# Graph convolution with layer norm: U^T on 64 partitions instead of 128, and a later load of x for batch 0

**Trace summary.** The page is one execution under the profiler, slowest core; times in us unless marked ns, Lnnn a source line. Parts: engine busy times, 40 slices in busy tenths (PEclk is TensorE's granted clock), DMA queues, the critical chain, the costliest instruction groups (busy, mean ns, idle before and its releaser), DMA issues.

```text
span 468.1 us, 7545 instructions
## 1 busy us (share of the span) xinstructions
PE 387.9 (83%) x2128; PEld 192.5 (41%) x2128; DVE 401.2 (86%) x1158; ACT 262.7 (56%) x1027; POOL 0.7 (0%) x6
## 2 busy tenths in 40 slices
PE   3945986998798997988888997988888997988980
PEld 1943532554334542443434542553334542443420
DVE  1798799899998999989998989898998999986264
ACT  2956531553638636674648635674648636674733
POOL 0000000000000000000000000000000000000000
PEclk9999899999899999998999998999999999999995
DMA  7999899997998899999999899998999899981011
GB/s 267 412 400 396 318 351 404 350 379 255 409 397 339 293 389 406 348 356 321 368 381 336 315 402 366 356 376 324 398 374 341 304 402 407 341 318 47 0 46 45
DMA packets 58071, 152.54 MB, mean 326 GB/s; under 512 B 6576, under 2 KB 12720, under 8 KB 57904
## 3 DMA queue, kind: packets, MB, share of 16 engines
q1 hardware_dynamic: 55728, 144.20, 81.4%
q10 hardware_dynamic: 2304, 7.87, 4.9%
HBM read 147.85 MB, written 4.19 MB: 325 GB/s over the span
## 4 chain that ended last, share of the span: by engine, by line
DVE 45%; PE 24%; DMA 19%; issue 5%; ACT 4%; SPq 1%; ACTq 0%; DVEq 0%
DMA L<-in_adj_t_dram 19%; DVE K L301 17%; DVE K L308 16%; PE acc L252 14%; PE psM L239 9%; DVE xz L353 5%; ACT low L459 2%; DVE xz L358 2%; DVE xs L345 1%; PE psY L262 1%; ACT psY L476 1%; DVE nwt L317 1%; DVE inv L314 1%; ACT psY L502 1%; DVE deg L333 1%
## 5 line engine op out<-in xcount | busy, mean ns | idle before, releaser
L252 PE MATMUL acc<-K,xs 128*64 128x512 f32 x640 | 186.0, 609 | 11.4 <-issue 9.8
L301 DVE TENSOR_TENSOR K<-K,L 128x1024 f32<-128x1024 f32 (+4 forms) x192 | 174.2, 908 | 21.0 <-DMA L<-in_adj_t_dram 20.3
L308 DVE SCALAR_TENSOR_TENSOR K<-K,A 128x1024 f32<-128x1024 f32 (+4 forms) x192 | 173.3, 906 | 0.0
L459 ACT ACTIVATE low<-psM 128x512 f32<-128x512 f32 x192 | 112.9, 596 | 67.0 <-PE psM L239 64.3
L252 PE MATMUL acc<-low,xs 128*64 128x512 f32 x384 | 126.1, 625 | 26.4 <-DVE xs L345 26.4
L239 PE MATMUL psM<-ident,K 128*128 128x128 f32 x960 | 125.3, 280 | 20.9 <-DVE K L308 19.4
L239 PEld LDWEIGHTS psM<-ident,K 128*128 128x128 f32 x960 | 105.1, 142 | 84.7 <-DVE K L308 47.1
L459 ACT ACTIVATE K<-psM 128x128 f32<-128x128 f32 (+2 forms) x96 | 35.8, 381 | 94.0 <-PE psM L239 93.8
L252 PEld LDWEIGHTS acc<-K,xs 128*64 128x64 f32 x640 | 48.3, 138 | 71.4 <-issue 69.0
L252 PEld LDWEIGHTS acc<-low,xs 128*64 128x64 f32 x384 | 32.5, 141 | 87.8 <-issue 52.8
L488 ACT ACTIVATE xz<-xz,shift,rstd 128x64 f32<-128x64 f32 x96 | 41.6, 433 | 0.0
(11 more groups left out here) (40 smaller groups left out, 141.7 us busy)
## 6 DMA issues: line engine op xcount, KB each, us to landing
K<-in_adj_dram SPq DMA_DIRECT2D x40, 448.0 KB, 6.0
L<-in_adj_t_dram SPq DMA_DIRECT2D x40, 448.0 KB, 5.9
K<-in_adj_dram SPq DMA_DIRECT2D x32, 512.0 KB, 5.9
L<-in_adj_t_dram SPq DMA_DIRECT2D x32, 512.0 KB, 4.5
K<-in_adj_dram SPq DMA_DIRECT2D x40, 384.0 KB, 5.7
L<-in_adj_t_dram SPq DMA_DIRECT2D x40, 384.0 KB, 5.7
K<-in_adj_dram SPq DMA_DIRECT2D x40, 320.0 KB, 6.3
L<-in_adj_t_dram SPq DMA_DIRECT2D x40, 320.0 KB, 5.9
```

The costliest lines, as they stand in the source:

```text
L252: last = nc.tensor.matmul(acc[h * C:(h + 1) * C, m * SQ:(m + 1) * SQ], xs[:, I * S + r, :], moving(I, 2 * m + h, r), start=(I == 0 and r = ...
L301: nc.vector.tensor_tensor(row_piece(p), row_piece(p), ring_piece(b * NP + p), ALU.add).then_inc(sum_done, 1)
L308: nc.vector.scalar_tensor_tensor(row_piece(p), row_piece(p), 1.0, a_piece(p), ALU.mult, ALU.mult, accum_out=part[:, t, k:k + 1]).then_inc( ...
L459: nc.scalar.activation(to, psM[:, g % S, 0:n * P], ACT.Copy, accum_out=part[:, J * S + c, 2 + I:3 + I]).then_inc(k_low, 1)
```

**Timings so far.**

| what | value |
|---|---|
| time, median of 3 runs | 470.17 us (467.11 to 473.38) |
| the profiled execution: its time | 469.86 us |
| the profiled execution: its span | 468.1 us |
| VectorE (DVE) busy | 401.2 us, 86% |
| TensorE (PE) busy | 387.9 us, 83% |
| ScalarE (ACT) busy | 262.7 us, 56% |
| products, one pass of 512 columns (L252) | 609 ns mean |
| outer products, one pass, into acc / psM (L228) | 1004 / 961 ns mean |
| DMA over the span | 152.54 MB, 326 GB/s |
| chain that ended last | DVE 45%, PE 24%, DMA 19%, issue 5%, ACT 4% |

**Computes.**

```python
Ws = 0.5 * (W + jnp.swapaxes(W, -1, -2))
A = jax.nn.sigmoid(U @ U.T)          # the same for all batches
K = Ws * A[None, :, :]
deg = jnp.maximum(K.sum(axis=-1), EPS)
d = jax.lax.rsqrt(deg)
K = K * d[:, :, None] * d[:, None, :]
x = _layernorm(x + w_scale * jnp.einsum('bnm,bmc->bnc', K, x), axis=-1)
```

**Patch.** U^T is stored in two copies on 64 partitions (512 KB) instead of four copies on 128 (1024 KB), the outer products take turns on two row groups instead of four, and ScalarE issues the load of x for batch 0 after the sigmoid of chunk 20 instead of chunk 4.

```diff
--- before.py
+++ after.py
@@ -17,6 +17,7 @@
     B = x.shape[0]
     P = 128
     R = 16
+    UG = 2
     N = u_t.shape[1]
     C = x.shape[2] * P // N
     NT = N // P
@@ -106,7 +107,7 @@
         a_at = [sum(NT - i for i in range(t)) * P for t in range(NT + 1)]
         A = sb("A", [P, a_at[NT]])
         L = sb("L", [P, RING])
-        UT = low[2, 1][:, :, :].rearrange("p r q -> p (r q)")
+        UT = low[2, 1][0:2 * R * UG, :, :].rearrange("p r q -> p (r q)")
         xz = sb("xz", [P, 3, NT, C])
         xs = sb("xs", [P, NT, C])
         yT = sb("yT", [P, 2, SQ])
@@ -222,7 +223,7 @@
         def _(pe):
             def outer(k):
                 t, q0, n = OUTER[k]
-                g = k % S
+                g = k % UG
                 if k >= NB:
                     pe.wait_ge(a_ready, k - NB + 1)
                 nc.tensor.matmul(outer_bank[k % NB][:, 0:n], UT[32 * g:32 * g + R, t * P:(t + 1) * P],
@@ -520,7 +521,7 @@
             act.dma_start(wsc[:, :], w_scale.partition_broadcast(P)).then_inc(s_in, 16)
             for k in range(NO):
                 sigmoid(k)
-                if k == S:
+                if k == 20:
                     load_x(0)
             act.wait_ge(part_zero, 1)
             for b in range(B):
@@ -595,8 +596,8 @@
     u = _np.asarray(inputs["L0_gnn_U"])
     b, n, c = x.shape
     p = 128
-    u_t = _np.zeros((p, n), u.dtype)
-    for g in range(4):
+    u_t = _np.zeros((64, n), u.dtype)
+    for g in range(2):
         u_t[32 * g:32 * g + u.shape[1]] = u.T
     wide = 8
     cuts = []
```

**Effect.** The kernel now needs 1.8% more time.

The change makes the kernel slower: 479.49 us median of 6 runs (476.90 to 481.32) against 471.00 us median of 6 for the kernel before (467.11 to 476.11) beside it. The ratio is 1.0182, 95% interval 1.0141 to 1.0223, so the loss is about 8.5 us and lies between 6.6 and 10.5 us. The profiled execution took 477.88 us, with a span of 476.1 us, 8.0 us over the span before.

A forecast was written before the change was run, and what follows sets the result against it. The prediction took TensorE's in-order outer products to bound the opening, starting the transposes 7 us later; with 2 us recovered and the earlier start not counted twice, +5 us gave 475 us, range 469 to 480.

The forecast's parts named there:

- The round of two takes as long as the round of four: In the opening on TensorE, two outer products of 512 columns on two row groups take 1.87 us, as four did.
- The way to no loss: Two row groups stream twice as fast as four, outer products end before 31 us, and the time is 469 us.
- How long the outer products take: TensorE's 40 outer products in the opening: 20 rounds x 1.87 us x 0.85, about 31.8 us, ending near 38.5 us.
- The start: Half of U^T is 0.52 MB less to load, 1.2 us at 422 GB/s, so TensorE starts near 6.5 us.
- The delay of the transposes: Batch 0's transposes, behind the last outer product on TensorE, start 7 us later than before.
- The first square root: On ScalarE behind eight mirrored chunks, before at 38.21 us; VectorE now waits for it until about 45 us.
- The slack: Before the change, some 6 us lie between the outer products' end (about 25 us) and the first transposes (31.4 us).
- What is made good: After the opening, 2 of the 7 us are recovered; VectorE is busy 55.1 of 60 us, so little is caught up.
- The load of x: Loading x of batch 0 later, near 25 us, costs nothing, as it is first used at about 42 us.
- A for the pieces: Pieces in the opening are not held up by A: TensorE's 1.9 ns a column is less than VectorE needs.

**Why the loss came, and which steps of the prediction held.**

**The main cause.** With two row groups two outer products take the 1.71 us in which four row groups did four. The last outer product therefore ends at 39.9 us instead of 25.1 us, and TensorE, which works in order, starts the transposes of batch 0 at 40.6 us instead of 31.4 us. VectorE needs their sums for the first degrees and stands still for 6.6 and 4.0 us. With the row groups alone changed (k % 2 for k % 4, loads untouched) the kernel took 480.26 us against 471.97. With four groups, and A complete at 26.7 us as before, but the transposes held back to 40.7 us by 14 us of added TensorE work, it took 480.32 us. So it is the lateness of the transposes that costs, not that of A and not a load. Nor does the clock of the later stages explain it: the mean granted clock of the two profiled executions is 0.974 before and 0.972 after.

**The round of two takes as long as the round of four.** The prediction said so, and it held: two outer products of 512 columns in two row groups take as long as four in four, as their passes of 512 columns last 1,052 ns in the median after and 1,056 ns before. The way to no loss that the prediction named, two groups streaming twice as fast as four, didn't come. The Trainium skill, page "TensorE: Matmul & The Clock Gate", section "Part 3: Packing small matmuls — row/col tiling", says that matmuls in different row groups run at the same time and start within a few ns of each other. This trace agrees for the first round: before, the first passes of two outer products start at 7.65 and those of the other two at 7.66 us.

**How long the outer products take.** The prediction took 1.87 us for a round and scaled it by the mean width, 0.85 of 512 columns: 31.8 us for 20 rounds. They took 32.8 us, from 7.07 to 39.85 us. Two errors nearly cancelled, and that is luck. A full product takes 1.71 us behind another one, and 1.87 us only in the first round; with 1.71 us the mean width gives 29.1 us. The mean width is wrong as well, since the row groups don't share the columns evenly. Nor do they wait for each other after each pair: in the kernel after, a pass of 512 columns into psM, the banks of products 12 to 15 (counted from 0), starts at 16.20 us, ahead of a pass of product 10 into psY at 16.61 us. Each group works through its own products, and the one with the most columns sets the time:

| kernel | most columns in one row group | at 1.71 us per 512 | measured |
|---|---|---|---|
| two groups, the change | 9,728 | 32.5 us | 32.8 us |
| two groups, columns of each row tile cut evenly | 8,875 | 29.6 us | 30.0 us |
| three groups | 6,272 | 20.9 us | 21.3 us |
| four groups, before | 4,864 | 16.2 us | 17.5 us |

With four groups ScalarE, which empties the banks, is busy without a break from 10 to 26 us, and the outer products also wait for it. With the columns cut evenly the transposes came 2.9 us earlier and the time was 476.16 us against 471.70, so the loss went down from 8.5 to about 5.3 us.

**The start.** The prediction let half of the load of U^T bring 1.2 us, its bytes over the full DMA rate. The first matmul came 0.58 us earlier (7.65 to 7.07 us), as the transfer still took 6.3 us from issue to landing, against 6.9 us. The full rate of 422 GB/s isn't there that early: from 4 to 7 us the DMA moved 213 to 230 GB/s in the kernel before, pieces asked for right behind U^T included. The saving by bytes was counted twice too high.

**The delay of the transposes.** The prediction had 7 us; it was 9.2 us. Of the difference 0.6 us is the start and 1.0 us the outer products. Another 0.8 us is a term that the prediction put at nothing: the transposes also wait until the sigmoids of the last outer products are done, from 39.85 to 40.61 us.

**The first square root.** The prediction let VectorE wait for it until about 45 us; its reciprocal came at 48.66 us, 10.2 us later than before (38.51 us), and so did the first use of d, the scaling of x (42.0 to 52.2 us). That is one more microsecond than the transposes were late. The first 42 transposes took 7.71 us against 6.26 us, since they ran at 421 ns each for 6.0 us after their start, against 2.7 us before (see the last section). Where this lasted 2.1 us only, with the transposes held back by added work, the reciprocal came 6.9 us after the first transpose instead of 8.1 us.

**The slack.** The prediction read 6 us of free time between the last outer product and the first transpose. That held: with three row groups the outer products ended at 28.7 instead of 25.1 us, and the kernel took 470.68 us against 471.97, no difference.

**What is made good.** The prediction let 2 of 7 us be recovered and kept 5. A batch scales x four times, once for each block of rows. The profiled executions show a lag of 10.2 us at the first scaling, 6.9 us at the second and 8.0 us at the end of the span. The dip to 6.9 us comes for the larger part from a low clock in that execution of the kernel before (47.8 to 51.2 us), which held up its second square root. The kernel with three row groups takes the same time as the kernel before within the interval, and its trace records no low clock between 35 and 72 us. Against it the change is 9.8 us behind at the first scaling, 8.3 us at the fourth and 8.1 us at the end. These are its first and fourth scaling:

```profile
42.41 0.42 DVE L345 TENSOR_TENSOR xs<-xz,d 128x256 f32<-128x256 f32 x1
...
78.39 0.42 DVE L345 TENSOR_TENSOR xs<-xz,d 128x256 f32<-128x256 f32 x1
```

So about 1.5 us come back, out of gaps that VectorE had in the next stage, and the rest stays: behind that it is busy 55.1 of 60 us. The recovery of 2 us was near that. The failed step is the size of the delay that enters: 7 us in the prediction, about 10 us measured, made up of the four terms above. So 475 us was forecast and 479.49 us measured.

**The load of x.** Forecast as free, and it is: alone, the later load took 472.24 us against 471.97. In the changed kernel it was asked for at 26.24 us and took 6.5 us, and x was first used at 52.2 us.

**A for the pieces.** Forecast as no hindrance, and VectorE's first multiplications by A (13.15 and 15.72 us after the change) show no idle time before them.

**What to carry to other kernels.**

A preparation that one engine does in order ahead of the main loop has a free length, up to the moment at which that engine's first work of the loop could start; find that moment in the timeline, and count a microsecond beyond it as lost, less the gaps that the bottleneck engine already had in the next stage. Add what stands between the two, here the last sigmoids. For matmuls with few rows, the number of row groups in use sets the rate, so add up the columns that each group gets and go by the largest sum, not by the mean width. A small load at the head of a full queue returns less than its bytes divided by the peak rate.

**What the runs showed of the hardware that was not expected.**

The outer products ran at the lower of TensorE's two rates for the whole opening, although the granted clock in the windows reads 1.00. Transposes of the kernel before, one line in two stretches, in the view of one source line (ns min/median/max, first and last start us); first from 31.4 to 34.0 us, then from 34.4 to 37 us:

```profile
L239 PE MATMUL psM<-ident,K x13: 331/421/446, 31.4 to 34.0; 128*128 128x128 f32 x13
...
L239 PE MATMUL psM<-ident,K x25: 272/273/299, 34.2 to 36.8; 128*128 128x128 f32 x25
```

The kernel after, from 40.6 to 46.4 us and from 46.9 to 48.1 us:

```profile
L240 PE MATMUL psM<-ident,K x28: 394/421/445, 40.6 to 46.4; 128*128 128x128 f32 x28
...
L240 PE MATMUL psM<-ident,K x13: 272/272/273, 46.7 to 48.0; 128*128 128x128 f32 x13
```

And passes of the products in the kernel before, from 48 to 52 us, where the granted clock is recorded as low, with that window:

```profile
L252 PE MATMUL acc<-K,xs x8: 727/1061/1117, 48.3 to 50.9; 128*64 128x512 f32 x8
...
48.00:52.00 4.00, 4.00 (x14) 1.22 (x13) 4.00 (x7) 0.93 (x4) 0.00 (x0) 0.60 1.00 353
```

A product's pass of 512 columns lasts 592 ns in the median later on, with a granted clock of 1.00, and 1,061 ns here, with 0.60; the outer products' passes of 512 columns last 1,052 to 1,056 ns in all of the opening, also after up to 32 us in which TensorE was hardly idle. By their durations they ran at 1.2 GHz, the lower of the two levels. So did the first transposes behind them, for 2.7 us before and 6.0 us after the change; the rate rose to that of 2.4 GHz among the transposes, and in no run of this case among the outer products.

The windows read 1.00 in this stretch because the record of the clock has no entry there. Its first entry, with the full clock, begins at 34.1 us in the trace of the kernel before and at 46.6 us in that of the kernel after, which is where the transposes become fast. The Trainium skill, page "TensorE: Matmul & The Clock Gate", section "Seeing it yourself", warns that recorded clock events have been seen to be unreliable. These rows show no wrong event, only a missing beginning; for that stretch the duration of one form of instruction is the witness. Whether the outer products would run faster behind other work wasn't tried.
